# Nine gathers per tile: a semaphore for each gather in place of batches of three

## What was changed

Each of the nine gathers of a tile counts on a semaphore of its own, shared by all tiles, and waits until the same gather of the tile ahead has landed. VectorE waits on nine semaphores before it uses a tile's rows, where it waited on three. Buffers, order and transfers are the same.

```diff
-        rows_in = [[sem(f"rows_in{k}{n}") for n in range(BATCHES)] for k in range(GROUP)]
+        rows_in = [sem(f"rows_in{c}") for c in range(ROWS - 1)]
...
-            def landed(n):
-
-                if n >= 0:
-                    tile, nth = n // BATCHES, n % BATCHES
-                    pool.wait_ge(rows_in[tile % GROUP][nth], 16 * BATCH * (tile // GROUP + 1))
-
             for v in range(T):
                 if v >= GROUP:
                     pool.wait_ge(summed, v - 3)
                 pool.wait_ge(idx_done, v + 1)
                 for c in range(ROWS - 1):
-                    if c % BATCH == 0:
-                        landed(BATCHES * v + c // BATCH - 2)
+
+                    at_least(pool, rows_in[c], 16 * v)
                     pool.indirect_dma_start(Gt[:, v % GROUP, c + 1, :], None, table0,
                                             bass.IndirectOffsetOnAxis(idx_now[:, v % GROUP, c:c + 1], 0))\
-                        .then_inc(rows_in[v % GROUP][c // BATCH], 16)
+                        .then_inc(rows_in[c], 16)
...
                     for c in range(ROWS - 1):
-                        if c % BATCH == 0:
-                            landed(BATCHES * (T + t) + c // BATCH - 2)
+                        pool.wait_ge(rows_in[c], 16 * (T + t))
                         pool.indirect_dma_start(Gt[:, t % GROUP, c + 1, 0:D], None, table1,
                                                 bass.IndirectOffsetOnAxis(idx_now[:, t % GROUP, c:c + 1], 0))\
-                            .then_inc(rows_in[t % GROUP][c // BATCH], 16)
+                            .then_inc(rows_in[c], 16)
...
             def score0(u, k, r, n):
-                for batch in range(BATCHES):
-                    dve.wait_ge(rows_in[r][batch], 16 * BATCH * n)
+                for c in range(ROWS - 1):
+                    dve.wait_ge(rows_in[c], 16 * (u + 1))
...
                 def score1(u, b, k, n):
-                    for batch in range(BATCHES):
-                        dve.wait_ge(rows_in[b][batch], 16 * BATCH * n)
+                    for c in range(ROWS - 1):
+                        dve.wait_ge(rows_in[c], 16 * (T + u + 1))
```

More of the change, by code:

```diff
@@ L35 @@
 GROUP = 4
-BATCH = 3
-BATCHES = 3
 QUARTERS = 4
```

## The program it belongs to

```python
h = jnp.maximum(_layernorm(x), 0.0)
# layer 0
h = h @ W
e = leaky_relu((h @ a1)[:, None] + (h @ a2)[None, :], 0.2)
x = x + elu(softmax(where(adj > 0, e, NEG)) @ h)
h = jnp.maximum(_layernorm(x), 0.0)
# layer 1
q, k, v = h @ Wq.T + bq, h @ Wk.T + bk, h @ Wv.T + bv
x = x + elu(softmax(where(adj > 0, q @ k.T / sqrt(128), NEG)) @ v)
```

## Baseline

| | |
|---|---|
| time, median of 3 (lowest, highest) | 1773.62 us (1767.76, 1775.12) |
| profiled execution | 1765.14 us, span 1763.4 us |
| PE, DVE, ACT busy | 1200.8, 1298.0, 764.6 us (68, 74, 43%) |
| POOL busy | 1148.1 us (65%) |
| gathers of the first layer (L580) | 576, 973 ns each, 305.3 us idle before them |
| gathers of the second layer (L612) | 576, 971 ns each, 184.0 us idle before them |
| DMA moved | 372.41 MB, 211 GB/s over the span |

### One profiled run, no edit

How to read it: one execution, slowest core, us unless ns; L and a number is a source line. 1 busy time by engine, 2 the same in 40 slices (tenths; PEclk the granted TensorE clock), 3 DMA queues, 4 the chain that set the end, 5 groups by cost and what they waited for, 6 DMA issues and landing times.

```text
span 1763.4 us, 23180 instructions
## 1 busy us (share of the span) xinstructions
PE 1200.8 (68%) x5314; PEld 922.7 (52%) x5362; DVE 1298.0 (74%) x6912; ACT 764.6 (43%) x1507; POOL 1148.1 (65%) x1206
## 2 busy tenths in 40 slices
PE   2666776677777667776765467677777777777675
PEld 1343444444444444444445356666666666666664
DVE  3477888887888888888888556676666677666675
ACT  2877677766776767766741211111111111111111
POOL 1236666666666666666677477777777777777773
PEclk9798777776777877777775566666566666565655
DMA  9989999999999999999923222222222222222221
GB/s 291 413 311 391 398 377 369 357 362 341 351 369 345 372 360 365 359 365 378 346 65 65 48 56 59 65 63 63 64 63 65 65 64 65 63 64 63 65 63 41
DMA packets 122263, 372.41 MB, mean 211 GB/s; under 512 B 34577, under 2 KB 67858, under 8 KB 89362
## 3 DMA queue, kind: packets, MB, share of 16 engines
q1 hardware_dynamic: 75458, 289.83, 43.7%
q0 software_dynamic: 38464, 81.08, 17.5%
q10 hardware_dynamic: 8208, 0.03, 0.3%
HBM read 358.12 MB, written 12.72 MB: 210 GB/s over the span
## 4 chain that ended last, share of the span: by engine, by line
DMA 30%; POOL 29%; DVE 16%; issue 15%; PE 6%; ACT 2%; SPq 1%; POOLq 0%; DVEq 0%; ACTq 0%
DMA arena<-table,arena 29%; POOL arena L580 14%; POOL arena L612 14%; DVE arena L884 4%; DVE arena L1133 3%; PE psum L1403 2%; ACT arena L1184 1%; DVE arena L1137 1%; PE psum L1363 1%; DMA table<-arena 1%; PE psum L1396 1%; SPq L446 1%; DVE arena L669 1%; ACT arena L1192 1%; DVE arena L902 1%
## 5 line engine op out<-in xcount | busy, mean ns | idle before, releaser
L580 POOL DMA_INDIRECT arena<-table,arena x576 | 560.7, 973 | 305.3 <-issue 140.1
L612 POOL DMA_INDIRECT arena<-table,arena x576 | 559.1, 971 | 184.0 <-issue 163.0
L1184 ACT ACTIVATE arena<-arena 128x2048 bf16<-128x2048 int32 x256 | 485.5, 1898 | 26.8 <-DMA arena<-in_adj_dram 26.5
L1410 PE MATMUL psum<-arena 128*128 128x131 f32 (+1 forms) x768 | 184.6, 403 | 261.2 <-DVE arena L877 261.2
L1363 PE MATMUL psum<-arena 128*128 128x512 bf16 x976 | 306.6, 468 | 16.6 <-ACT arena L1184 12.3
L1410 PEld LDWEIGHTS psum<-arena 128*128 128x128 f32 x768 | 153.1, 290 | 274.2 <-issue 269.8
L884 DVE SCALAR_TENSOR_TENSOR arena<-arena 128x131 f32<-128x131 f32 (+1 forms) x768 | 269.6, 351 | 15.5
L1396 PE MATMUL psum<-arena 128*128 128x18 f32 x768 | 147.4, 324 | 166.3 <-DVE arena L849 166.1
L1133 DVE SCALAR_TENSOR_TENSOR arena<-arena 128x129 f32<-128x129 f32 x448 | 102.0, 290 | 198.0 <-DMA arena<-table,arena 198.0
L1396 PEld LDWEIGHTS psum<-arena 128*128 128x128 f32 x768 | 136.4, 261 | 198.4 <-DVE arena L849 197.8
L1363 PEld LDWEIGHTS psum<-arena 128*128 128x128 bf16 x1024 | 122.1, 123 | 161.2 <-issue 96.9
(11 more groups left out here) (199 smaller groups left out, 1967.5 us busy)
## 6 DMA issues: line engine op xcount, KB each, us to landing
arena<-in_adj_dram SPq DMA_DIRECT2D x256, 1024.0 KB, 7.7
arena<-table,arena POOLq DMA_INDIRECT x1152
table<-arena POOLq DMA_DIRECT2D x32, 132.0 KB, 6.1
arena<-table SPq DMA_DIRECT2D x64, 66.0 KB, 7.4
table<-arena SPq DMA_DIRECT2D x16, 256.0 KB
arena<-table SPq DMA_DIRECT2D x64, 64.0 KB, 1.9
out_dram<-arena SPq DMA_DIRECT2D x16, 256.0 KB, 2.4
arena<-in_x_dram SPq DMA_DIRECT2D x4, 0.5 KB, 12.4
```

Of the source, the lines that this page charges most:

```text
L580: pool.indirect_dma_start(Gt[:, v % GROUP, c + 1, :], None, table0, bass.IndirectOffsetOnAxis(idx_now[:, v % GROUP, c:c + 1], 0))\
L612: pool.indirect_dma_start(Gt[:, t % GROUP, c + 1, 0:D], None, table1, bass.IndirectOffsetOnAxis(idx_now[:, t % GROUP, c:c + 1], 0))\
L1184: nc.scalar.activation(mask[:, k, q * QUARTER:(q + 1) * QUARTER], adj_sb[:, k, q, :], ACT.Relu, accum_out=sum_all[:, bass.ds(tile, 1), q:q ...
L1410: last = nc.tensor.matmul(acc_ps[k][:, 0:width], weighted[:, c, :], Gt[:, r, OWN + c, 0:width], start=(c == 0), stop=(c == CHUNKS - 1))
```

## Timing with the edit

The kernel now needs 3.2% less time.

The changed kernel takes 1716.93 us in the median of eight runs (1711.1 to 1719.28), against 1774.07 us for the kernel before; the ratio is 0.9683, with a 95% interval of 0.9663 to 0.9704. That is 57 us off. One of the eight executions of the kernel before took 4469.7 us, for a reason that stays open, and such a slow run does not count in the ratio. The two profiled executions lie 44.9 us apart (spans of 1763.4 and 1718.5 us).

A forecast was written before the change was run, and what follows sets the result against it. The prediction took the DMA engines to bound the first layer after the change, at 13.1 us a tile. Saving 0.5 us on some 62 tiles, 31 us off 1773.6, gave 1742 us, range 1708 to 1770.

The forecast's parts named there:

- The landing waits: First layer, GpSimd before gathers: 76.8 us in 400 us, 2.6 us a tile, would go with nine issues, 11.3 us, between.
- The DMA engines: First layer: already full at 82.1% and 15.8%, the only thing left to hold the tile above VectorE's 12.05 us.
- VectorE's own 12.05 us: First layer: VectorE's pace a tile without its waits for gathers, which were 46.6 us, or 1.6 us a tile.
- the starting value: First layer before the change: 13.64 us a tile, from nine gathers a tile and 29.3 tiles in 400 us.
- the value after: First layer after the change: 13.1 us a tile, taken between 13.4 (unchanged packet times) and about 12.3 (adjacency at 421 GB/s).
- The added waits: VectorE's queue: six more waits a tile at 0.05 us each, 0.3 us, hidden wherever VectorE would wait anyway.
- The feared way to 1812 us: DMA engines give nothing; added waits show on VectorE, then GpSimd: 0.3 us on 128 tiles, 38 us; slower had chance 0.07.
- The second layer: GpSimd issues without pause, 11.49 us a tile, landing waits 2.4 us in all; nothing gained or lost.

## Afterwards

### Why the prediction was right in direction and low in size

**The cause of the gain is the distance between a gather and the one it waits for.** With batches of three that wait two batches back, the first gather of a batch could start four issues of 1.25 us, 5.0 us, after the gather it waits for; with the first layer's traffic a gather takes about 6 us to land (in the changed kernel 5.9 in the median, at most 7.0). So batches stalled: 104 of the layer's 576 gathers have the idle time before them put down to a landing, 137.0 us in all. The change moved the gather waited for to nine back, 11.3 us. The time a tile is the time from the first to the last start of VectorE's first operation on a packed tile (L709 before), over 63 steps:

| each gather or batch waits for | distance in gathers | us a tile | landing waits of GpSimd, first layer |
|---|---|---|---|
| each gather, 4 back | 4 | 14.45 | 228.1 us |
| batches of three, 2 batches back (before) | 4, 5, 6 | 13.77 | 137.0 us |
| each gather, 6 back | 6 | 13.03 | 6.7 us |
| batches of three, 3 batches back | 7, 8, 9 | 13.02 | 5.5 us |
| each gather, 9 back (the change) | 9 | 13.05 | 2.1 us |

The old batches with their own semaphores, made to wait one batch further back, took 1715.46 us where the kernel before took 1764.56 us beside them; the new semaphores with a distance of four took 1811.12 us. The semaphores and the finer grain are therefore not the cause. Nor is it the cause that more than six gathers can be in flight: nine semaphores with a distance of six took 1714.18 us.

**The landing waits were expected to go, and went.** The prediction took 2.6 us a tile of GpSimd's landing waits off; in 400 to 800 us they fell from 76.8 to 0.9 us, and VectorE's 46.6 us for gathers went with them.

**The DMA engines were expected to take over as the bound before VectorE's own 12.05 us, and did.** Adjacency loads landed after 7.4 us in the middle of the layer and now after 23.2 us, and ScalarE, which waited for hardly any, now waits 72.9 us in 400. With an eighth of the adjacency left unread the kernel took 1678.25 us, and the layer ran at 12.16 us a tile in the middle, with VectorE busy 93%, near the 12.05 us that the prediction had worked out as VectorE's pace. Stores of the second layer's table go through the queue of the adjacency loads and take as long (22.8 us); the chain of the changed kernel runs through both.

**The size came out low, and in the traces mostly by the starting value.** The prediction set the tile at 13.64 us before and 13.1 after, and took 0.5 us on 62 tiles, 31 us. Measured over 63 steps it was 13.77 before and 13.05 after, 0.72 us, 45.6 us. Of the 14.6 us between them, 8 are the starting value, 0.13 us a tile too low (it was read from 264 gathers between 400 and 800 us, 29.3 tiles; VectorE started on 29.0 in that window, 13.79 us a tile); 3 are the value after; and 3 are the rounding of 0.54 us to 0.5 and one tile fewer. The other 12 us of the 57 lie between executions and in no stage: the profiled runs differ by 44.9 us, all of it in the first layer, and in the second set of runs the kernels of 13.02 and 13.03 us a tile gained 49 and 50 us.

**That the value after came so near is in part luck.** It was picked between 13.4 us, which holds if the packets of the two queues take the time they took before, and 12.3 us, at the rate before the gathers began, and nothing was worked out for the place between. The packet times did not stay: bytes over packet time were 125.41 MB / (0.821 x 400 us) = 382 GB/s for the adjacency's queue before and 134.33 / (0.859 x 400) = 391 GB/s after, and 280 and 328 GB/s for the gathers' queue. The share rose from 98 to 100%, the rate from 359 to 384 GB/s, 7%. So a share of 98% was not the end of the engines' rate.

The Trainium skill says in "DMA: Bandwidth & Descriptors", section "Issuing engines are not separate DMA queues", that transfers issued from different engines run on the same 16 DMA engines and interleave there. By that rule a gather slows when the adjacency is being read, and the trace agrees: 5.9 us to land in the first layer, 2.6 us in the second, where no adjacency is read, and 2.6 us for the first layer's own last 41 gathers, from 884 us on, when the adjacency has been read.

**The added waits were expected to hide, and nothing shows of them.** Three waits of VectorE a tile (the batches, one further back) gave a ratio of 0.9717 (0.9686 to 0.9748), nine waits 0.9683 (0.9663 to 0.9704). The feared way to 1812 us, queue waits of 0.05 us that show on 128 tiles, did not come about. In the first layer VectorE has idle time to hide them in; whether they would show where VectorE alone sets the pace was not tried.

**The second layer was expected to stay, and stayed.** From the first gather to the last it took 733.4 us before and 738.5 after. The same nine semaphores took 736.0 us in the run with less adjacency, 734.2 us with a distance of four and 732.9 us with a distance of six, so the 5 us are no cost of the waits. The second layer is held by GpSimd's issue of 1.25 us a gather, and a gather lands there in 2.6 us, less than any of the distances.

### What to carry to other kernels

A cap on transfers in flight is priced by the time between a transfer's start and the start of the one that waits for it, set against the landing time in that stage: with 1.25 us an issue and 6 us to land, four back stalls and six back hardly does, and more than six buys nothing (five was not tried). Batching such waits leaves the shortest distance in force (here four, though up to six were in flight), so look at the batch's first member. Before counting the gain, find what the freed stage will then ask of the shared resource: here VectorE's pace lay 1.7 us a tile below the kernel before, and only 0.7 us of that was gained, since the adjacency loads took over.

### What the runs showed of the hardware that was not expected

A DMA share near 1 tells little of how near the bound is. It read 0.99 in the kernel before at 361 GB/s (500 to 700 us), 1.00 in the changed kernel at 380 GB/s, and 0.99 again at 361 GB/s with an eighth of the adjacency unread, where VectorE was busy 93% of the time and no adjacency load was waited for. The landing time of the large loads (400 to 800 us) told the second from the other two: 7.4, 23.2 and 8.4 us. In the changed kernel 27 of the 40 slices of 10 us stood between 387 and 401 GB/s, the others between 287 and 386, and in the window of 200 to 300 us the mean was 396 GB/s.

The time of a gather did not grow when the loads beside it queued: 6.0 us in the middle of the layer with loads that took 23.2 us, and 6.0 us with loads that took 8.4 us. The wait was borne by the transfers of the loads' own queue, small ones too: the load of a tile's own rows, 66 KB, went from 7.5 to 22.1 us with the change, and the 13.8 us that VectorE still waits in 400 us are for it. Why the two queues share the engines like this was not tried.
